# First collect of a graph kernel: ScalarE copies the next group's keys between the negation and the distances of this group's far lanes

## What was changed

ScalarE's order within the first collect is changed. The negation of group q comes first, then the copies of group q+1's keys, then the distances and the relu of group q. The keys of group 0 are copied ahead of the loop. The two later collects keep their order of instructions.

```diff
+            def far_negs(l, i, q):
                 far, near = FAR_TILES2[l], NEAR2[l]
                 act.activation(rel_neg2[:, 0:far], dst_key[:, bass.ds(i * (16 * CH) + (2 * CH * q + near), far), 0], ACT.Copy,
                                scale=-1.0).then_inc(neg2_ready, 1)
+
+            def far_hots2(l, i, q):
+                far, near = FAR_TILES2[l], NEAR2[l]
+                if l > 0:
+                    far_negs(l, i, q)
                 act.wait_ge(neg2_ready, i * 8 + (l * G2 + q + 1))
...
             def copy_keys(i, q):
-                act.wait_ge(got_in[q], i * 16 + got_by(0, q))
-                keys_of = got[q][:, 0, :].rearrange("p (t c) -> p t c", c=RW)
+                act.wait_ge(got_in[q % 8], i * 16 + (16 * (q // 8) + got_by(0, q % 8)))
+                keys_of = got[q % 8][:, 0, :].rearrange("p (t c) -> p t c", c=RW)
...
-            def keys_turn(i, q):
-                copy_keys(i, q)
+            def keys_turn(i, q, ahead=True):
                 act.wait_ge(key_copied, i * 8 + (q + 1))
+                far_negs(0, i, q)
+                if ahead:
+                    copy_keys(i, q + 1)
                 far_hots2(0, i, q)
 
             act.wait_ge(pacc_ready, G)
             act.wait_ge(p3_done, 1)
+            copy_keys(0, 0)
             for q in range(8):
                 keys_turn(0, q)
...
             for q in range(G2 % 8):
-                keys_turn(G2 // 8, q)
+                keys_turn(G2 // 8, q, ahead=q + 1 < G2 % 8)
```

More of the change, by code:

```diff
@@ L937, in _ @@
                 copy_pieces(LAST, q)
-            def far_hots2(l, i, q):
+            def far_negs(l, i, q):
                 far, near = FAR_TILES2[l], NEAR2[l]
```

## The computation

```python
def _L0_gnn_ref(x, edge_index, W1, b1, W2, b2):
    src, dst = (edge_index[0], edge_index[1])
    xs, xd = (x[src], x[dst])
    F_s = householder(reflection(xs, xd))     # relu(concat @ W1.T + b1) @ W2.T + b2
    F_d = householder(reflection(xd, xs))
    L_sd = -jnp.einsum('eki,ekj->eij', F_s, F_d)
    ...
    msg_s = coef[:, None] * jnp.einsum('eij,ej->ei', L_sd, xd)
    msg_d = coef[:, None] * jnp.einsum('eji,ej->ei', L_sd, xs)
    out = x - jnp.zeros_like(x).at[src].add(msg_s) - jnp.zeros_like(x).at[dst].add(msg_d)
    return jax.nn.relu(out)

def gcn_conv(h, W, b):                        # twice
    hw = h @ W
    msg = hw[row] * norm[:, None]
    agg = jax.ops.segment_sum(msg, col, num_segments=N)
    return agg + b

x = _layernorm(x + _L0_gnn_ref(x, edge_index, ...), axis=-1)
x = _layernorm(x + _L1_gnn_ref(x, edge_index, ...), axis=-1)
```

## The kernel as it stood

| what | value |
|---|---|
| median of 3 runs | 7583.84 us |
| the profiled execution | 7577.16 us, its span 7575.0 us |
| first collect, first key copy L961 (start) | 4877.8 us |
| first collect, last key copy L961 (start) | 5483.3 us |
| groups in it | 293 |
| from 4880 to 5480 us: busy | ACT 535.86, DVE 497.90, PE 407.48, POOL 315.82 of 600 us |
| from 4880 to 5480 us: granted clock, DMA share | 0.54, 0.39 |
| key copies L960, L961, L962, median of one | 223, 201, 296 ns |
| VectorE per group: L1745, L1919, L1754 | 1.08, 0.55, 0.25 us |

### One profiled run, no edit

How to read it: one execution, slowest core, us unless ns; L and a number is a source line. 1 busy time by engine, 2 the same in 40 slices (tenths; PEclk the granted TensorE clock), 3 DMA queues, 4 the chain that set the end, 5 groups by cost and what they waited for, 6 DMA issues and landing times.

```text
span 7575.0 us, 249079 instructions
## 1 busy us (share of the span) xinstructions
PE 4900.6 (65%) x87094; PEld 4249.7 (56%) x87094; DVE 6450.4 (85%) x9639; ACT 4919.4 (65%) x13554; POOL 2749.8 (36%) x2219
## 2 busy tenths in 40 slices
PE   1442000477666999999999999766656655566554
PEld 0331000466665888888888888655556544455443
DVE  4779995444446999999999999888899999999999
ACT  1664113122224889898889888888856677566776
POOL 5223205567662222222222222255400188300686
PEclk6665555788887888888888888755556699766899
DMA  3100000588884333333333333233479744799445
GB/s 61 8 7 9 3 14 11 209 301 298 304 302 139 112 111 113 110 112 111 111 113 113 112 109 112 86 99 99 95 229 292 252 120 120 168 297 295 142 120 95
DMA packets 510718, 1043.93 MB, mean 138 GB/s; under 512 B 125668, under 2 KB 316484, under 8 KB 497572
## 3 DMA queue, kind: packets, MB, share of 16 engines
q1 hardware_dynamic: 376804, 761.05, 29.9%
q0 software_dynamic: 113920, 281.72, 15.7%
q10 hardware_dynamic: 19904, 0.13, 0.2%
HBM read 756.46 MB, written 286.18 MB: 138 GB/s over the span
## 4 chain that ended last, share of the span: by engine, by line
PE 29%; DVE 24%; issue 23%; ACT 10%; DVEq 6%; another core or an unknown queue 3%; ACTq 3%; POOL 2%; DMA 1%; SPq 0%; POOLq 0%
PE ps L1103 7%; PE ps L1175 6%; PE ps L1133 4%; PE ps L1238 4%; DVE wide_hotb L1976 3%; DVE keys L1455 3%; PE ps L1164 3%; PE ps L1203 2%; DVEq L1903 2%; ACT apartb L947 2%; DVE xs_ring L1853 2%; DVE keys L1454 2%; ACTq L991 1%; ACT step_lo L740 1%
## 5 line engine op out<-in xcount | busy, mean ns | idle before, releaser
L640 POOL DMA_INDIRECT xs_ring<-xd_rows,src_idx x488 | 595.8, 1221 | 1914.0 <-DVE xs_ring L1853 1773.4
L1175 PEld LDWEIGHTS ps<-w2c,hid 128*128 128x128 f32 x7808 | 968.5, 202 | 8.0 <-ACT hid L905 1.2
L1976 DVE TENSOR_SCALAR wide_hotb<-sw_inb,slot_id 128x2048 bf16<-128x2048 bf16 x976 | 923.2, 1015 | 57.2 <-PE ps L1238 57.0
L1745 DVE TENSOR_TENSOR wide_hotb<-dst_key,iota_b 128x1792 bf16<-128x1792 bf16 x879 | 951.0, 1082 | 8.9 <-ACT dst_key L962 4.5
L1175 PE MATMUL ps<-w2c,hid 128*128 128x32 f32 x7808 | 952.8, 283 | 0.7 <-ACT hid L905 0.7
L1238 PE MATMUL ps<-wide_tabb,wide_hotb 128*128 128x48 bf16 x15616 | 640.6, 207 | 359.7 <-DVE wide_hotb L1976 217.6
L1103 PE MATMUL ps<-row_tab,dst_hot 128*128 128x64 bf16 x15744 | 654.5, 203 | 287.4 <-issue 236.1
L640 POOL DMA_INDIRECT got<-val_rows,dst_idx x296 | 390.8, 1320 | 1188.3 <-DMA val_rows<-val_out 1095.6
L1238 PEld LDWEIGHTS ps<-wide_tabb,wide_hotb 128*128 128x128 bf16 x15616 | 591.9, 112 | 408.5 <-ACT val_out L1002 308.2
L1103 PEld LDWEIGHTS ps<-row_tab,dst_hot 128*128 128x128 bf16 x15744 | 575.9, 104 | 366.3 <-issue 333.7
L1133 PEld LDWEIGHTS ps<-wide_tab,wide_hot 128*128 128x128 bf16 x23424 | 606.8, 96 | 297.7 <-issue 193.9
(11 more groups left out here) (421 smaller groups left out, 11971.3 us busy)
## 6 DMA issues: line engine op xcount, KB each, us to landing
dw_in<-dst_wide SPq DMA_DIRECT2D x96, 1312.0 KB
xd_rows<-xd_out SPq DMA_DIRECT2D x128, 984.0 KB
sw_in<-src_wide SPq DMA_DIRECT2D x244, 512.0 KB, 3.9
sw_inb<-src_wide SPq DMA_DIRECT2D x244, 512.0 KB, 5.2
val_rows<-val_out SPq DMA_DIRECT2D x488, 192.0 KB, 4.2
sw_inb<-src_byte SPq DMA_DIRECT2D x244, 256.0 KB, 4.5
msg_rows<-msg_out SPq DMA_DIRECT2D x244, 200.0 KB, 2.1
dw_in<-dst_byte SPq DMA_DIRECT2D x32, 656.0 KB
```

Source lines behind the costliest of these rows:

```text
L640: return pool.indirect_dma_start(out=into, out_offset=None, in_=table, in_offset=bass.IndirectOffsetOnAxis(index, 0))
L1175: last = mm(ps_v[:, h * CH + t, :], hid[:, t % 4, at:at + P], w2c[:, :], start=False, stop=h == 1 and t == CH - 1)
L1745: return v.tensor_tensor(to.rearrange("p t (j k) -> p t j k", k=2), rel.unsqueeze(2).to_broadcast(shape), iota_b[:, 0:w].rearrange("p (j k ...
L1976: last = v.tensor_scalar(wide_hot2[q % 2][:, half, :], sw_in2[q][:, :], slot_id[:, half:half + 1], None, ALU.is_equal)
```

## Forecast, written ahead of the run

ScalarE was taken to bound the first collect: its steps sum to 1.69 us a turn, 1.73 with loop overhead against 2.07, saving 293 x (2.07 - 1.73) = 100 us. Less a few us for coupling: 7487 us, range 7460 to 7520.

## On the chip

The edit saved 1.4% of the run time.

| | before | after |
|---|---|---|
| median of 10 runs each | 7582.56 us | 7477.63 us |
| lowest and highest | 7561.91, 7618.52 us | 7452.67, 7510.26 us |
| the profiled execution's span | 7575.0 us | 7456.3 us |

The ratio of after to before is 0.9857, with a 95% interval of 0.9836 to 0.9878. The change makes the kernel 105 us faster.

A forecast was written before the change was run, and what follows sets the result against it.

The forecast's parts named there:

- ScalarE bounds the stage: First collect: the chain of waits runs over ScalarE's own lines and its issue only; 2.03 us a turn, 605.5 us over 293 groups.
- the filled waits: ScalarE's turn, first collect: other work fills the 0.43 us from key copy to negation and 0.23 us from negation to distances.
- the look-ahead: Experiments' rival, first collect: the gain is VectorE and GpSimd getting keys and freed buffers earlier, 7478 us; no chance given.
- The sum: ScalarE's turn, first collect: 0.41 + 0.12 + 0.23 + 0.20 + 0.73 = 1.69 us, 1.73 with loop overhead; 100 us saved.
- the loop's end: First collect: overhead at the loop's end makes ScalarE's turn 1.73 us instead of 1.69 (2.07 against 2.03 before).
- relu to next: ScalarE's turn, first collect: the step from the relu to the next operation stays at 0.41 us.
- negation to next: ScalarE's turn, first collect: with copies behind the negation, the next operation starts after about 0.12 us instead of 0.23.
- three key copies to the distances: ScalarE's turn, first collect: 0.23 us for two steps between key copies, then an estimated 0.20 us to the next operation.
- distances to relu: ScalarE's turn, first collect: the step from the distances to the relu stays at 0.73 us.
- the coupling of engines so close together: First collect: a few us taken off the saving because three engines run so close together, giving about 7487 us.
- VectorE is the next bound, just below: First collect: VectorE's three operations need 1.635 us a group, as in the third collect without a pause, just below ScalarE's turn.
- The way to the other side: First collect: late gathers or longer TensorE waits for far lanes give about 2.15 us, 7607 us; chance of slower 0.02.

## Afterwards

### Why the prediction was right

**The main cause.** In the first collect ScalarE works through a fixed order of six kinds of operations for each of 293 groups, and no other engine's work is as long (VectorE's three operations take 1.635 us a group where nothing holds them, ScalarE's turn took 2.07 us on average). Two of its steps were waits for its own last result that other work could fill: from the start of the last key copy to the negation 0.43 us passed, and from the negation to the distances 0.24 us. The change puts the next group's key copies between negation and distances, where they fill the second wait, and by the time the next negation comes its keys are long ready, so that the first is gone as well. The steps behind the same two operations became 0.20 and 0.09 us. The median turn fell from 2.04 to 1.65 us with the same operations in it, the collect from 605.4 to 497.5 us, and the kernel from 7582.56 to 7477.63 us (ratio 0.9857, 0.9836 to 0.9878).

**ScalarE bounds the stage: right.** The prediction took this from the chain of waits, which ran over ScalarE alone, and from a turn that had no pause but those between an operation and the one that uses its result. With VectorE's addition let past its wait for the keys in the kernel before, the collect took 605.3 us against 605.4: the 0.31 us of idle time of VectorE only moved to another place.

**It is the filled waits, not the look-ahead: right.** The keys ahead of the negation, with the look-ahead kept and only the second wait open again, gave a turn of 1.79 us and a collect of 537.6 us. The changed kernel with a wait for the new keys put back, look-ahead and order kept, gave 1.80 us and 538.7 us. Each wait alone costs 40 to 41 us of the 108. Both openings together would cost 81 us, if they add up; the remaining 27 us are 0.09 us a turn, and they match the 0.10 us by which the step behind the keys was longer when it led to the negation (0.43 us) than when a wait was put ahead of the distances (0.33 us). In the trace of the kernel before, a register operation of the negation's line (0.06 us, and 0.05 us behind it) stands in that step. The prediction counted all 0.23 us of it as the wait for the keys; 0.10 us of them were this work of the queue, which the change hides as well. No run opened both waits at once: that the prices add up is argued.

**The sum: the right form, some 8 us small.** The forecast was 7487 us (7460 to 7520), measured 7477.63 us. Predicted were 1.69 us a turn and 1.73 with the loop's end, measured 1.65 and 1.70. Step by step, forecast against measured: relu to next 0.41 and 0.42; negation to next 0.12 and 0.09; three key copies to the distances 0.43 and 0.43; distances to relu 0.73 and 0.71. The saving was put at 100 us and was 107.9 us in the stage. The step taken for the negation was that behind a key copy, 0.12 us, and negation and copy do not have the same one: the shorter operation has the shorter step. A few microseconds were also taken off for the coupling of engines so close together, and no such loss shows. The mean turn is 0.06 us above the median after and 0.04 us before, and both come from three turns in every eight, around the end of the loop, which handles eight groups: 2.23, 2.12 and 2.11 us where the others take 2.03 to 2.04 before, 1.95, 1.73 and 1.73 us where the others take 1.65 after.

**What a wait for its own result costs ScalarE.** Without one, the next operation starts 0.09 us before the last has ended: the negation takes 0.187 us and the next starts after 0.09 us, the last key copy takes 0.296 us and the next starts after 0.20 us. With one, it starts 0.03 us after the end: 0.22 us for the negation, 0.33 us for the key copy. So each such wait costs 0.12 to 0.13 us, here 293 times. The Trainium skill (ScalarE: Activation LUTs, section "What ACT_TABLE_LOAD costs") says that an activation with immediate scale and bias takes 186 ns plus 0.833 ns an element, that each pointer operand adds about 93 ns, and that activations back to back overlap by about 93 ns. The trace agrees: the negation of two elements takes 0.187 us in the median, the key copy of 16 elements with a bias operand 0.296 us (0.292 us by an estimate from that page's figures), and the overlap is 0.09 us. The 0.03 us that a wait adds beyond the lost overlap are from the runs.

**VectorE is the next bound, just below: right.** It needs 1.635 us a group for the same three operations where nothing holds it (third collect), and in the first collect after the change it was idle for 5.1 us of 450 us. Yet ScalarE still sets the pace. One more small operation of ScalarE, 0.09 us in the turn and 26 us in 293 groups, lengthened the collect by 29.6 us, so at full price; one more of VectorE, 0.08 us in the turn and 23 us in 293 groups, lengthened it by 2 us. The median turn of ScalarE, 1.65 us, is hardly above VectorE's 1.635, but the three longer turns in every eight at the loop's end raise the mean to 1.70. GpSimd is not the bound either, although its gathers now start 1.71 us apart: the pace followed ScalarE's added operation, and the gathers kept a constant lead over the key copies. A page that shows VectorE busy for 98.6% of a stage looks like a VectorE bound, and here it was none. Its busy time was 1.68 us a group there against 1.635 in the third collect, since its short waits take overlap away before they show as idle time.

**The way to the other side didn't come.** ScalarE now waits for the gather of group q+1 before the far lanes of group q. The prediction's counter case was that gathers land late or TensorE waits longer for the far lanes, 2.15 us a turn and 7607 us. There is almost no idle time behind a gather: of all idle time ahead of operations on the `dst_half` tile, 9.4 us in 2 waits end with the landing of a first-collect gather, and before the change it was 8.9 us in 1. The second half did come, at no price: from 4900 to 5350 us TensorE waited 47.3 us in 63 waits for ScalarE's far lanes after, and before no such wait is listed. TensorE isn't the bound, and the turn is 1.70 us.

### What to carry to other kernels

When one engine's queue is the chain, look at the time from each start to the next and not at busy time: an operation right behind the one whose result it needs costs here 0.12 to 0.13 us of lost overlap and wait, and work of the next group, put between the two, takes that away without removing an instruction. Price it as the difference of two measured steps, one with and one without the dependence, times the number of turns, and cap it by the next engine's rate where nothing holds that engine. To find the bound between two engines that are both busy for over 95%, add a small operation to each in turn and see whose price shows.

### What the runs showed that I had not expected

- What stands behind a wait in the queue counts too. The same wait for the keys cost 0.33 us ahead of the distances (fixed addresses) and 0.43 us ahead of the negation (an address that changes with the group). The trace has a register operation of 0.06 us there; that the changing address is its reason was not tried by itself.
- TensorE's granted clock in the first collect was 0.54 before and 0.77 after (1 being 2.4 GHz and 0.5 being 1.2 GHz), 0.66 and 0.64 with one of the waits open again, 0.51 with VectorE's addition moved, 0.74 with the additional ScalarE operation, and 0.91 with the additional VectorE operation. The last had nearly the same turn as the changed kernel (1.66 against 1.65 us). It made no difference to the time: the collect took 497.5 us at 0.77 and 499.5 us at 0.91. Why the clock differs between kernels of the same pace stays open.
- A gather took GpSimd 315.82 / 289 = 1.09 us before and 1.39 us after in the first collect (385.6 us for 277), and 1.74 us with VectorE's addition moved in the kernel before (384.51 us for 221), whose turn was as long as before. No time followed from it. In the changed kernel the gathers stay 3 to 4 groups ahead of the key copies all through the collect (a gather's instruction ends about 5.2 us before its keys are copied), and 5 groups before the change (10.7 us). Why a gather takes longer stays open.
